# Transposes evacuated eight at a time instead of four in an eight-core attention and feed-forward kernel

## The chip, the cores and the metric

The kernel runs on all 8 cores of one Trainium2 chip. Each core works alone on its own share: core c takes batch c // 2 and half c % 2 of the sequence, and no data passes between cores. The metric is the device time of one execution in microseconds (us), that of the slowest core.

## What is computed

One "sandwich" layer on x of shape (4, 8192, 1024): a global attention block, then a stack of six local-attention and feed-forward layers, each block wrapped in a layer norm and a residual. Cut to what matters:

```python
def _L0_attn_ref(x, W_spin, b_spin, W_global, W_J, beta):
    s = x @ W_spin.T + b_spin
    global_influence = mean(s, axis=1) @ W_global.T
    scores = (s @ W_J.T) @ s.T / 32
    return tanh(beta * (s + global_influence + softmax(scores) @ s))

def _L0_ffn_ref(x, ...):
    for i in range(6):
        # 16 heads of 64, windows of 256 keys looking one window back, rotary q and k
        x = attn_layer(shift_tokens(x), Wqkv[i], ...) + x
        # layer norm, 1024 -> 2 x 2730, a * gelu(gate), 2730 -> 1024
        x = ffn_layer(shift_tokens(x), ln_g[i], ln_b[i], W1[i], b1[i], W2[i], b2[i]) + x
    return x

x = x + layernorm(_L0_attn_ref(layernorm(x), ...))
x = x + layernorm(_L0_ffn_ref(layernorm(x), ...))
```

## The kernel before

A tile is 128 rows of x. A core holds 64 tiles and computes 50 of them. All instructions go into per-engine lists in the order in which the Python code makes them; each engine works its list strictly in that order, and semaphores tie the lists together. Nothing is reordered later.

The stages, in order:

- **s stage** (64 tiles): layer norm, transpose of the tile (call at L571), product with W_spin, store of s to HBM.
- **Global attention** (10 groups g of 5 query tiles): for a group, 5 query tiles are transposed (L641) and multiplied by W_J. Then 16 blocks of 4 key tiles follow. Each block transposes its 4 key tiles by four calls in a row (L693, 8 sources each), and then does 5 query steps: scores (L706, 8 matmuls of 512 columns), maximum, exp, a transpose of the 4 probability pieces (L733, with `group=MB`, which is 4), and the product with s (L744). After the 16 blocks comes an epilogue on DVE and ACT.
- **Six layers**, each four sweeps over 50 tiles: attention (`attn_tile`), first and second part of the first feed-forward product (`f1a_tile`, `f1b_tile`), and the second product (`f2_tile`).

What the change touches is the helper `tbatch`, through which nearly all transposes go. It takes a list of sources (blocks of 128 columns, or 64 for the heads of q and k). For each group of `group` sources it has TensorE transpose them one after the other into one of two halves of a PSUM region, `pTb[0]` and `pTb[1]`, 1024 bf16 values wide each, and then has one copy on ACT (L437) move the whole group to SBUF. The halves alternate within one call, and each call begins with half 0 (`gidx = 0`). `guard` remembers the last copy out of each half; the first transpose of a group waits for it. With `scale2` (only in `f1a_tile`) the copy is a multiplication on DVE (L444) followed by an addition in place (L448).

The calls, with their numbers of sources:

| call | stage | sources | calls in all | what waits for it |
|---|---|---|---|---|
| L571 | s stage | 8 | 64 | W_spin matmuls L578 |
| L641 | query tiles of a group | 8 | 50 | W_J matmuls L655 |
| L693 | key tiles of a block | 8 | 640, four in a row | score matmuls L706 |
| L733 | probabilities | 4, `group=MB` | 800 | matmuls L744 |
| L886 | attention, input tile | 8 | 300 | QKV matmuls L896 |
| L987 | attention, q heads | 16 | 300 | L994 |
| L990 | attention, k heads | 16 | 300 | L994, a DVE operation |
| L1088 | attention output | 8 | 300 | Wo matmuls L1093 |
| L1161 | f1a, with `scale2` | 8 | 300 | matmuls L1190 |
| L1243 | f2 | 20 | 300 | L1248 and then matmuls L1257 |
| L1248 | f2, `group=1` | 1, twice a tile | 600 | matmuls L1257 |

Of the kernel before, what the change touches and what calls it, by code (L numbers as in the profile page):

```python
# [217 lines left out]
def build_program(cfg):  # L218
# [51 lines left out]
    def pe(fn, waits=(), drain=False):  # L270
        return P.op("pe", fn, waits, cPE, drain)

    def dve(fn, waits=(), drain=False):
        return P.op("dve", fn, waits, cDVE, drain)

    def act(fn, waits=(), drain=False):
        return P.op("act", fn, waits, cACT, drain)
# [134 lines left out]
    pTb = [pS.ap().bitcast(BF16)[:, 2048:3072],  # L412
           pS.ap().bitcast(BF16)[:, 3072:4096]]

    def tbatch(srcs, dstf, rows=128, pin=128, pewaits=(), group=4,
               scale2=None, ee="act"):
        ev = None
        gidx = 0
        first = True
        for i0 in range(0, len(srcs), group):  # L420
            n = min(group, len(srcs) - i0)
            b = gidx % 2
            gidx += 1
            w = list(pewaits) if first else []
            first = False
            if guard["b%d" % b] is not None:
                w.append(guard["b%d" % b])
            for k in range(n):
                tk = pe(lambda e, i=i0 + k, k=k, b=b, rows=rows, pin=pin:
                        e.transpose(pTb[b][0:rows, pin * k:pin * (k + 1)],  # L430
                                    srcs[i](), ident[0:pin, 0:pin]),
                        waits=w if k == 0 else [])
            psrc = (lambda b=b, rows=rows, n=n, pin=pin:
                    pTb[b][0:rows, 0:n * pin].rearrange("p (a w) -> p a w", a=n))
            if scale2 is None:
                if ee == "act":
                    ev = act(lambda e, i0=i0, n=n, psrc=psrc: e.copy(  # L437
                        dstf(i0, n), psrc()), waits=[tk])
                else:
                    ev = dve(lambda e, i0=i0, n=n, psrc=psrc: e.tensor_copy(  # L440
                        dstf(i0, n), psrc()), waits=[tk])
            else:
                s1f, s2f = scale2
                ev = dve(lambda e, i0=i0, n=n, psrc=psrc, s1f=s1f: e.tensor_tensor(  # L444
                    dstf(i0, n), psrc(),
                    s1f(i0, n).rearrange("p (a u) -> p a u", u=1)
                    .broadcast_to([128, n, 128]), ALU.mult), waits=[tk])
                ev = dve(lambda e, i0=i0, n=n, s2f=s2f: e.tensor_tensor(  # L448
                    dstf(i0, n), dstf(i0, n),
                    s2f(i0, n).rearrange("p (a u) -> p a u", u=1)  # L450
                    .broadcast_to([128, n, 128]), ALU.add), drain=True)
            guard["b%d" % b] = ev
        return ev
# [105 lines left out]
    for j in range(NS):  # L559
# [9 lines left out]
                                                scale=small[:, 8:9]), waits=[nm])  # L569
        war_xin[sl] = lnt  # L570
        tv = tbatch([lambda i=i: lnT[:, 128 * i:128 * (i + 1)] for i in range(8)],  # L571
                    lambda i0, n: lnTT[:, 128 * i0:128 * (i0 + n)]
                    .rearrange("p (a w) -> p a w", a=n), pewaits=[lnt])
# [29 lines left out]
        pewaits=[cast])  # L603
# [27 lines left out]
    for g in range(NW // QG):  # L631
        for qt in range(QG):
            sl = qt % 2
            lw = [war_sst[sl]] if war_sst[sl] else []
            if g == 0 and qt < 2:
                lw.extend(snap("st_s0", "st_s1"))
            ldq = sp(lambda e, g=g, qt=qt, sl=sl: e.dma_start(
                sstr[sl][:, 0:D], ds[(g * QG + qt) * 128:(g * QG + qt + 1) * 128, :]),
                "sst%d" % sl, waits=lw)
            sqT3 = sqT.rearrange("p (i w) -> p i w", i=8)  # L640
            ev = tbatch([lambda i=i, sl=sl: sstr[sl][:, 128 * i:128 * (i + 1)]  # L641
                         for i in range(8)],
                        lambda i0, n, qt=qt, sqT3=sqT3: sqT3[:, i0:i0 + n,
                                                            128 * qt:128 * (qt + 1)],
                        pewaits=[ldq] + ([war_sqT] if war_sqT else []))
            war_sst[sl] = ev
# [25 lines left out]
        for mb in range(NS // MB):  # L672
# [14 lines left out]
            srcs = []  # L687
# [4 lines left out]
            for sl4 in range(MB):  # L692
                stv = tbatch(srcs[8 * sl4:8 * (sl4 + 1)],  # L693
                             lambda i0, n, sl4=sl4, sTm3=sTm3:
                             sTm3[:, i0:i0 + n, 128 * sl4:128 * (sl4 + 1)],
                             pewaits=([ldb] + ([im] if mb == 0 else []))
                             if sl4 == 0 else [ldb])
            war_sst[ssl] = stv
            for qt in range(QG):
# [20 lines left out]
                if prev_ptk is not None:  # L720
# [16 lines left out]
                             pewaits=[pact], group=MB)  # L737
# [657 lines left out]
```

How the kernel before makes its waits and increments, by code:

```python
            def body(e):  # L188
                for fn, waits, inc, v, drain in self.streams[ename]:
                    for (ch, val) in waits:
                        m = remap.get(ch.name)
                        if m is not None:
                            val = m[val]
                        e.wait_ge(ch.sem, val)
                    if drain:
                        e.drain()
                    ins = fn(e)
                    if inc is not None:
                        m = remap.get(inc.name)
                        if m is None or v in m:
                            if ins is None:
                                ins = e.nop()
                            ins.then_inc(inc.sem, inc.step)
```

## Time and profile before

| | us |
|---|---|
| time before, median of 2 runs | 71975.81 (71880.12 to 72071.51) |
| the profiled execution | 71973.77 |
| its span, slowest core (core 4) | 71972.2 |
| spans of the eight cores | 71696.8 to 71972.2 |

| engine | busy us | share of the span |
|---|---|---|
| TensorE matmuls (PE) | 31187.5 | 43% |
| DVE | 20830.1 | 29% |
| ACT | 14113.7 | 20% |
| GpSimd (POOL) | 1340.2 | 2% |

The mean granted clock of TensorE was 0.65 of full speed. PE, DVE and ACT add to 92% of the span. In a timeline row, the first number is the start in us, the second the length in us of the x instructions that were merged, and the bracket tells how long the engine had been idle and what released it. PEld is the weight load, which overlaps PE.

### The profile page before, as it was taken

Reading aid. Unit: us, or ns where it says so; the run is one execution under the profiler, and the core shown is the slowest. Engines: PE = TensorE matmul, PEld = TensorE weight load, DVE = VectorE, ACT = ScalarE, POOL = GpSimd, SP = SyncE. Lnnn points to the kernel's source line nnn. Section 1 sums busy time; section 2 is a strip of 40 time slices with the busy share of each in tenths; the row PEclk is TensorE's granted clock in tenths of the full one; section 3 lists DMA queues with packets and bytes.
Section 4 is the critical chain, followed back from the end, with each engine's and each line's share of the span. In section 5 each row is a group of like instructions: output and inputs, shape, how many; then the busy total and the mean of one; then the engine's idle time right before and its main releaser. Section 6 shows DMA issues by size and latency. Waiting matters only on the chain.

```text
span 71972.2 us, 534891 instructions; the slowest of 8 cores (71696.8 to 71972.2 us)
## 1 busy us (share of the span) xinstructions
PE 31187.5 (43%) x152356; PEld 14990.8 (21%) x152356; DVE 20830.1 (29%) x52906; ACT 14113.7 (20%) x29113; POOL 1340.2 (2%) x2502
## 2 busy tenths in 40 slices
PE   4555554333455333463334543334633345433345
PEld 1222221111122111121111221111211112211122
DVE  3222222333322333313333223333133332233332
ACT  1222222222112222112221122221122211222111
POOL 0000000000000000000000000000000000000000
PEclk6666666555676555775556765567755567655677
DMA  1000001000111000120001110001200011100011
GB/s 39 26 24 27 23 26 33 14 14 14 35 46 52 14 14 22 40 70 14 14 14 36 50 47 14 14 24 39 69 14 14 14 38 55 39 14 14 27 38 70
DMA packets 773841, 2173.03 MB, mean 30 GB/s; under 512 B 90710, under 2 KB 206000, under 8 KB 769072
## 3 DMA queue, kind: packets, MB, share of 16 engines
q1 hardware_dynamic: 473648, 1188.64, 5.2%
q0 software_dynamic: 297344, 950.17, 4.5%
q8 instruction: 1328, 21.76, 0.1%
q14 instruction: 1521, 12.46, 0.1%
HBM read 1741.68 MB, written 673.13 MB: 34 GB/s over the span
## 4 chain that ended last, share of the span: by engine, by line
PE 41%; DVE 20%; ACT 15%; issue 10%; DVEq 8%; DMA 5%; POOL 0%; another core or an unknown queue 0%; ACTq 0%; SPq 0%; POOLq 0%
DVEq L196 8%; PE ps_pD L1257 5%; ACT sb_arena L1044 5%; PE ps_pD L744 4%; ACT sb_arena L437 3%; PE ps_pA L896 3%; DMA sb_arena<-xA 3%; PE ps_pS L430 3%; PE ps_pA L1190 3%; PE ps_pB L896 3%; PE ps_pS L1011 2%; PE ps_pD L1093 2%; DVE ps_pS L1020 2%; PE ps_pS L1190 2%; PE ps_pB L1196 2%
## 5 line engine op out<-in xcount | busy, mean ns | idle before, releaser
L430 PE MATMUL ps_pS<-sb_ident,sb_arena 128*128 128x128 bf16 (+1 forms) x32632 | 3969.4, 279 | 20334.7 <-DVE sb_arena L968 6130.6
L430 PEld LDWEIGHTS ps_pS<-sb_ident,sb_arena 128*128 128x128 bf16 (+1 forms) x32632 | 2823.9, 131 | 22040.2 <-issue 21958.1
L437 ACT COPY sb_arena<-ps_pS 128x512 bf16<-128x512 bf16 (+3 forms) x6808 | 3538.8, 557 | 16834.5 <-PE ps_pS L430 16739.1
L1060 PE MATMUL ps_pA<-sb_ident,sb_arena 128*128 128x128 bf16 x7200 | 958.0, 304 | 9215.9 <-ACT sb_arena L1044 9215.9
L1044 ACT ACTIVATE sb_arena<-ps_pS,sb_small,sb_rq 128x384 bf16<-128x384 f32 x4800 | 3157.7, 667 | 8322.3 <-DVE sb_small L1033 8322.2
L1257 PE MATMUL ps_pD<-sb_arena 128*128 128x512 bf16 (+1 forms) x13200 | 3611.2, 436 | 185.7 <-ACT sb_arena L437 185.7
L1204 ACT ACTIVATE sb_arena<-sb_scrA 128x512 bf16<-128x512 f32 (+1 forms) x1800 | 1048.2, 582 | 12805.3 <-DVE sb_scrA L1201 12805.2
L1020 DVE TENSOR_TENSOR ps_pS<-ps_pS,sb_arena 128x1024 f32<-128x1024 f32 x1200 | 1478.6, 1232 | 5602.6 <-PE ps_pS L1011 5602.6
L917 DVE TENSOR_REDUCE sb_small<-sb_scrD 128x16 f32<-128x1024 bf16 x300 | 365.9, 1220 | 9407.8 <-ACT sb_scrD L915 9407.8
L744 PE MATMUL ps_pD<-sb_arena 128*128 128x512 bf16 x6400 | 2752.7, 607 | 750.8 <-ACT sb_arena L437 750.8
L1190 PE MATMUL ps_pA<-sb_arena 128*128 128x512 bf16 x4800 | 2100.2, 617 | 2163.4 <-DMA sb_arena<-xnT 1365.6
L1060 PEld LDWEIGHTS ps_pA<-sb_ident,sb_arena 128*128 128x128 bf16 x7200 | 673.2, 134 | 9500.7 <-issue 9500.7
L896 PE MATMUL ps_pA<-sb_arena 128*128 128x512 bf16 x7200 | 2257.9, 470 | 798.8 <-ACT sb_arena L902 267.1
L896 PE MATMUL ps_pB<-sb_arena 128*128 128x512 bf16 x7200 | 1830.7, 400 | 801.4 <-ACT sb_arena L902 267.3
L1028 DVE TENSOR_REDUCE sb_small<-ps_pS 128x4 f32<-128x1536 f32 x1200 | 2109.7, 1758 | 191.0 <-DVE ps_pS L1023 191.0
L1190 PE MATMUL ps_pS<-sb_arena 128*128 128x512 bf16 x4800 | 1473.6, 463 | 1528.4 <-DVE sb_arena L1212 1528.4
L750 DVE SCALAR_TENSOR_TENSOR sb_arena<-sb_arena,sb_small,ps_pD 128x1024 f32<-128x1024 f32 x800 | 1024.1, 1280 | 3822.0 <-PE ps_pD L744 3800.6
L1011 PE MATMUL ps_pS<-sb_kTr,sb_arena 64*128 64x128 bf16 x14400 | 1742.1, 308 | 521.7 <-DVE sb_arena L994 521.7
L1257 PEld LDWEIGHTS ps_pD<-sb_arena 128*128 128x128 bf16 (+1 forms) x13200 | 1386.3, 108 | 2370.0 <-issue 1481.3
L1076 PE MATMUL ps_pD<-sb_vring,sb_arena 128*128 128x64 bf16 x14400 | 957.9, 238 | 2089.9 <-ACT sb_arena L1068 2089.9
L1093 PE MATMUL ps_pD<-sb_arena 128*128 128x512 bf16 x4800 | 1634.4, 515 | 296.6 <-ACT sb_arena L437 296.6
L1201 DVE TENSOR_TENSOR sb_scrA<-ps_pB,sb_arena 128x512 f32<-128x512 f32 x600 | 414.9, 691 | 4448.7 <-PE ps_pB L1196 4448.7
(209 smaller groups left out, 43387.7 us busy)
## 6 DMA issues: line engine op xcount, KB each, us to landing
sb_xin<-xB SPq DMA_DIRECT2D x600, 512.0 KB, 4.7
sb_arena<-mscr SPq DMA_DIRECT2D x300, 682.5 KB, 4.5
sb_arena<-s_hbm SPq DMA_DIRECT2D x160, 1024.0 KB, 5.5
sb_xin<-xA SPq DMA_DIRECT2D x300, 512.0 KB, 4.0
xB<-sb_xo_sb POOLq DMA_DIRECT2D x300, 512.0 KB, 5.3
xA<-sb_xo_sb POOLq DMA_DIRECT2D x250, 512.0 KB, 2.9
mscr<-sb_arena POOLq DMA_DIRECT2D x300, 384.0 KB, 2.8
mscr<-sb_arena POOLq DMA_DIRECT2D x300, 298.5 KB, 3.0
```

What stands on the lines that cost most here:

```text
L196: e.drain()
L430: e.transpose(pTb[b][0:rows, pin * k:pin * (k + 1)], srcs[i](), ident[0:pin, 0:pin]),
L437: ev = act(lambda e, i0=i0, n=n, psrc=psrc: e.copy(dstf(i0, n), psrc()), waits=[tk])
L744: pvm = pe(lambda e, ck=ck, ch2=ch2, ssl=ssl: e.matmul(pD[:, 512 * ch2:512 * (ch2 + 1)], PT_a[:, 128 * ck:128 * (ck + 1)], sstr[ssl][:, D ...
L896: mm = pe(lambda e, pp=pp, ch=ch, k=k: e.matmul(pp[:, :], lnT[:, 128 * k:128 * (k + 1)], wqkv[:, 3 * D * k + 512 * ch: 3 * D * k + 512 * ( ...
L1011: smm = pe(lambda e, hh=hh, h0=h0, ck=ck, slot=slot, src_qT=src_qT: e.matmul(pS[:, 512 * hh + 128 * ck: 512 * hh + 128 * (ck + 1)], src_qT ...
L1020: dve(lambda e, mk=mk: e.tensor_tensor(rps()[:, :, 0:256], rps()[:, :, 0:256], brd(mk[:, 0:256], 4, 256), ALU.add), waits=[smm, ld4], drai ...
L1028: dve(lambda e: e.reduce_max(mx4, rps()[:, :, 0:384], AX.X), waits=[ms2], drain=True)
L1044: pacts.append(act(lambda e, hh=hh, h0=h0: e.activation(P_sb[:, 384 * hh:384 * (hh + 1)], pS[:, 512 * hh:512 * hh + 384], AF.Exp, bias=sma ...
L1093: wm = pe(lambda e, ch=ch, k=k: e.matmul(pD[:, 512 * ch:512 * (ch + 1)], aT_sb[:, 128 * k:128 * (k + 1)], wo[:, D * k + 512 * ch: D * k + ...
L1190: mma = pe(lambda e, ppa=ppa, k=k, cw0=cw0, wc=wc: e.matmul(ppa[:, 0:wc], lnT[:, 128 * k:128 * (k + 1)], wbuf[:, wstride * k + cw0: wstrid ...
L1257: mm = pe(lambda e, ch=ch, k=k, rows=rows: e.matmul(pD[:, 512 * ch:512 * (ch + 1)], mT_sb[0:rows, 128 * k:128 * k + 128], w2[0:rows, D * k ...
```

## The change

The default of `group` in `tbatch` goes from 4 to 8. The whole diff:

```diff
-    def tbatch(srcs, dstf, rows=128, pin=128, pewaits=(), group=4,
+    def tbatch(srcs, dstf, rows=128, pin=128, pewaits=(), group=8,
                scale2=None, ee="act"):
```

A call with 8 sources is now one group: eight transposes into half 0 and one operation over 1024 columns, where it was four into half 0, four into half 1 and two operations over 512. A call with 16 sources is two groups instead of four. L1243 has groups of 8, 8 and 4 in halves 0, 1 and 0, where it had five groups of 4. Eight blocks of 128 bf16 values fill a half exactly. L733 and L1248 pass their own `group` and stay as they are. The number of transposes does not change; the copies at L437 go from 8008 to 4854, and L444 and L448 from 600 to 300 each.

## Rows read from the trace of the kernel before

**Rows 1.** The page: busy time by engine, and the chain that ended last.
```profile
PE 31187.5 (43%) x152356; PEld 14990.8 (21%) x152356; DVE 20830.1 (29%) x52906; ACT 14113.7 (20%) x29113; POOL 1340.2 (2%) x2502
...
PE 41%; DVE 20%; ACT 15%; issue 10%; DVEq 8%; DMA 5%; POOL 0%; another core or an unknown queue 0%; ACTq 0%; SPq 0%; POOLq 0%
```
**Rows 2.** Groups by line: busy us, mean ns of one, idle time before, its releaser.
```profile
L437 ACT COPY sb_arena<-ps_pS 128x512 bf16<-128x512 bf16 (+3 forms) x6808 | 3538.8, 557 | 16834.5 <-PE ps_pS L430 16739.1 <-issue 3.8
...
L1084 DVE TENSOR_TENSOR sb_arena<-ps_pD,sb_rinvb 128x1024 bf16<-128x1024 f32 x300 | 367.5, 1225 | 1246.1 <-PE ps_pD L1076 1246.1
```
**Rows 3.** Timeline, attention tile: the call at L886, and a copy of 768 columns.
```profile
15015.46 1.01 PE L430 MATMUL ps_pS<-sb_ident,sb_arena 128*128 128x128 bf16 x8 [10.32 <-DMA sb_arena<-xA]
15016.14 1.07 ACT L437 COPY sb_arena<-ps_pS 128x512 bf16<-128x512 bf16 x2 [16.89 <-PE ps_pS L430]
...
15017.35 1.01 PE L896 MATMUL ps_pA<-sb_arena 128*128 128x512 bf16 x2 [0.88 <-ACT sb_arena L437]
...
15074.37 0.80 ACT L1066 COPY sb_arena<-ps_pA 128x768 bf16<-128x768 bf16 x1 [1.89 <-PE ps_pB L1060]
```
**Rows 4.** Windows: length, busy us (x) of PE, PEld, DVE, ACT, POOL, granted clock, DMA, GB/s.
```profile
1459.00:12500.00 11041.00, 6105.76 (x22648) 2401.33 (x22648) 2864.39 (x7312) 2270.28 (x4920) 63.91 (x120) 0.67 0.08 26
12500.00:18530.00 6030.00, 1983.15 (x12763) 1177.03 (x12763) 1865.62 (x4280) 1437.61 (x2998) 83.68 (x157) 0.59 0.06 15
...
31402.00:32240.00 838.00, 619.19 (x2921) 265.39 (x2920) 79.23 (x116) 157.44 (x333) 28.22 (x53) 0.82 0.29 97
```
**Rows 5.** Timeline, one query step: the L733 transposes at the full clock, and their copy.
```profile
5036.33 0.38 PE L430 MATMUL ps_pS<-sb_ident,sb_arena 128*128 128x128 bf16 x4 [2.65 <-ACT sb_small L726]
...
5036.81 0.59 ACT L437 COPY sb_arena<-ps_pS 128x512 bf16<-128x512 bf16 x1 [0.71 <-PE ps_pS L430]
```
**Rows 6.** Timeline, the first transposes of three f2 tiles that follow each other.
```profile
31418.85 0.62 PE L430 MATMUL ps_pS<-sb_ident,sb_arena 128*128 128x128 bf16 x8
...
31435.60 0.62 PE L430 MATMUL ps_pS<-sb_ident,sb_arena 128*128 128x128 bf16 x8
...
31453.11 0.62 PE L430 MATMUL ps_pS<-sb_ident,sb_arena 128*128 128x128 bf16 x8
```
**Rows 7.** Timeline, one key block: transposes, six of eight copies, then scores.
```profile
5024.48 1.06 PE L430 MATMUL ps_pS<-sb_ident,sb_arena 128*128 128x128 bf16 x8
...
5026.62 3.49 ACT L437 COPY sb_arena<-ps_pS 128x512 bf16<-128x512 bf16 x6 [0.33 <-PE ps_pS L430]
...
5028.55 0.87 PE L430 MATMUL ps_pS<-sb_ident,sb_arena 128*128 128x128 bf16 x8 [0.34 <-ACT sb_arena L437]
...
5030.35 3.33 PE L706 MATMUL ps_pB<-sb_arena 128*128 128x512 bf16 x8 [0.93 <-ACT sb_arena L437]
```
**Rows 8.** By line, the widest copy-like ACT operation: min/median/max ns.
```profile
L567 ACT ACTIVATE sb_arena<-sb_xin,sb_small x64: 1239/1239/1241, 89.4 to 1379.6; 128x1024 bf16<-128x1024 f32 x64
```
**Rows 9.** Timeline, attention tile: copies of q and k heads.
```profile
15057.33 1.06 ACT L437 COPY sb_arena<-ps_pS 64x512 bf16<-64x512 bf16 x2 [0.36 <-PE ps_pS L430]
...
15059.57 1.03 PE L430 MATMUL ps_pS<-sb_ident,sb_arena 128*64 128x128 bf16 x8 [1.85 <-DVE sb_arena L983]
...
15061.69 1.06 ACT L437 COPY sb_kTr<-ps_pS 64x512 bf16<-64x512 bf16 x2 [0.36 <-PE ps_pS L430]
```
**Rows 10.** Timeline, f1a tile: first and last of the four DVE operations.
```profile
19026.72 0.69 DVE L444 TENSOR_TENSOR sb_arena<-ps_pS,sb_lng 128x512 bf16<-128x512 bf16 x1 [2.66 <-PE ps_pS L430]
...
19028.86 0.69 DVE L448 TENSOR_TENSOR sb_arena<-sb_arena,sb_lnb 128x512 bf16<-128x512 bf16 x1
```
**Rows 11.** Timeline, f2 tile: first copies, the fifth copy, and L1257.
```profile
22003.87 0.70 PE L430 MATMUL ps_pS<-sb_ident,sb_arena 128*128 128x128 bf16 x8
...
22004.40 1.07 ACT L437 COPY sb_arena<-ps_pS 128x512 bf16<-128x512 bf16 x2 [14.05 <-PE ps_pS L430]
...
22006.89 0.59 ACT L437 COPY sb_arena<-ps_pS 128x512 bf16<-128x512 bf16 x1 [0.17 <-PE ps_pS L430]
...
22009.21 1.01 PE L1257 MATMUL ps_pD<-sb_arena 128*128 128x512 bf16 x2 [0.60 <-ACT sb_arena L437]
```

## Prediction

> **What bounds the kernel now.** I read the page first. PE is busy 43% of the span, DVE 29% and ACT 20%, 92% together, and the chain that ended last goes through all three: 41% PE, 20% DVE, 15% ACT [rows 1]. No engine is the bound; the kernel is a chain in which mostly one engine works at a time. So the length of each handover from TensorE to the copy and back counts, and the busy sum of ACT doesn't.
>
> The groups by line show that the copy at L437 was waited into place by the transposes (L430): of 16834.5 us of idle time ahead of it, 16739.1 us ended with L430 [rows 2]. The reader is to see that ACT stands ready when the transposes end.
>
> The timelines give the handovers. In an attention tile eight transposes start at 15015.46, the first copy starts 0.68 later, both copies are over at 15017.21, and L896 starts 0.14 after that [rows 3]. The first copy starts when four transposes are done, so the last four run under it. This overlap is what the change takes away inside a group of eight.
>
> **Prices.** TensorE's clock stands at one of two levels, 1.2 GHz (low) or 2.4 GHz (full), and the mean granted share was 0.67 in global attention, 0.59 in the first attention sweep and 0.82 in a stretch of f2 [rows 4]: mostly low in attention, mostly full in f2. At the low clock eight transposes take 1.01 us and the first copy starts 0.68 after the first transpose [rows 3]. At the full clock four take 0.38 and the copy starts 0.48 after [rows 5], and eight take 0.62 [rows 6]. So the last transpose's end is followed by the copy after 0.10. Waiting for eight instead of four moves the copy by about 0.43 at the low clock (1.01 + 0.10 against 0.68) and 0.24 at the full one. After a copy PE goes on 0.14 later (15017.21 to 15017.35) in most places, 0.24 later at L706 (5030.11 to 5030.35) [rows 3, 7].
>
> The profile has no copy of 1024 columns from PSUM. A copy of 512 takes 0.59 [rows 5], one of 768 takes 0.80 [rows 3]: 0.21 for 256 columns, so about 1.01 for 1024. Two copies of 512 back to back take 1.07, as they overlap by 0.11 [rows 3]. The merged copy therefore saves 0.06. Bounds: 0.80, the narrower copy, from below, and 1.24 from above, an f32 read of 1024 with scale and bias pointers [rows 8]. I take 1.01, as the two copy rows lie on a line with it.
>
> The Trainium skill bears on this in "Perfetto Trace Analysis", section "Optimizing Scalar/DVE Operations". It says that each Scalar operation carries a fixed access overhead, about 51 ns on PSUM, so grouping helps a saturated engine; and that where the engine is not saturated but makes bubbles on others, "breaking up instructions may allow work to be completed sooner". The second half speaks against this change, and the trace agrees that ACT is not saturated (20%) [rows 1]. By its 51 ns alone, over some 2550 merged copies, the estimate would be 130 us faster; by the rule of breaking up, slower. The sum below doesn't use either.
>
> **The change, call by call.**
>
> *Single calls of eight, L571, L886, L1088.* TensorE waits for everything before and PE waits for the copy after. Each gets 0.43 − 0.06 = 0.37 longer at the low clock, at which all of these calls stand in the rows I read (x8 in 1.01). 600 calls in attention: +222 us. 64 in the s stage: +24 us. At the full clock it would be 0.18, or 108 and 12.
>
> *Key blocks, L693.* Here lies most. Before, 32 transposes and 8 copies ran through two alternating halves from 5024.48 to 5030.35, 5.87 us, the copies nearly without a gap (six in 3.49) [rows 7]. Now each call is one group and each call begins with half 0, so the four calls all use half 0: the eight transposes of the next call wait for the copy of the call before. Half 1 lies idle, and copy and transposes no longer overlap. A call costs 1.01 + 0.10 + 1.01 + 0.14 = 2.26 at the low clock and 1.86 at the full one. The rows show the first eight slow (1.06) and the later ones fast (0.87 with the wait in it). I take the first and the fourth call as slow, since by the fourth the block has been mostly idle, and the two between as fast: 2.26 + 1.86 + 1.86 + 2.26 + 0.10 for the longer way to L706 = 8.34. That is +2.5, and L706's 8 matmuls, which took 3.33, may fall wholly into the low clock (8 x 512 columns at 1.2 GHz are 3.41, with 0.2 of filling about 3.6), another 0.2. So +2.7 a block, 160 blocks: +432 us. Bounds: +1.7 (all four calls fast, 7.54) and +3.5 (all slow, 9.14, and L706 too).
>
> *Query tiles, L641.* The same serial order, in 10 groups; the first copy waits for the epilogue, the later calls for loads of s. Two serial calls at the front and one longer call at the end make about 1 us a group, an estimate: +10 us.
>
> *q and k heads.* 16 sources, two groups, both halves in use. Before, from 15059.57 the copies ended at 15062.75. Now the first copy starts at +1.11, the two copies of 1.01 overlap by 0.1 and end at +3.03, against +3.18. That is −0.15 on the path to L994 for k, −45 us in 300 tiles. For q it is hidden: its copies ended at 15058.39 and k's transposes wait until 15059.57 for DVE [rows 9]; if DVE were 1.2 us faster it would be worth another 45.
>
> *f1a.* Four DVE operations of 0.69 end at 19029.55, 2.83 after the first started [rows 10]. A DVE operation of this kind over 1024 columns takes 1.225 [rows 2], so two take 2.53 with a gap of 0.08; but they start 0.43 later. Together +0.13, 300 tiles: +39 us. At the full clock −0.06, −18 us.
>
> *f2.* Before, the fifth copy ended at 22007.48, 3.61 after the first transpose [rows 11]. Now: first copy at +0.76 (0.53 plus 0.24 at the full clock), ending at +1.77; the second group is in half 1 and ready, ending at +2.68; the third needs half 0 from +1.91, is ready in time and ends at +3.17. That is −0.44, 300 tiles: −132 us. The two single transposes behind it stay as they are.
>
> Loads: no DMA moves in any queue. The key loads are issued a block ahead and f2's loads a tile ahead, so both stay hidden. In attention the x loads follow the store of the tile before, so the tile is serial and its added time is not hidden by anything.
>
> Sum: 432 + 24 + 10 + 222 − 45 + 39 − 132 = +550 us. The profiled execution took 71973.77 with a span of 71972.2, which is 2 us below the median of the runs. So 71975.8 + 550 = **72,525 us**, 0.8% slower. This measurement can tell about 2% from no change, so the verdict would be "same".
>
> **The rivals.**
>
> *A: the clock eats or gives back the small terms.* Three f2 tiles in a row took 16.75 and 17.51 us with the same instructions and equally fast first transposes [rows 6]: which clock the 44 matmuls meet is worth 0.76 us, more than the change's 0.44. So f2 may save nothing (+132) or 1.2 us a tile (−228 more), and attention may get back its 177 by a better clock. The times are 72,660 and, with both gains, 72,120. Chance 15% for one of the ends, within 2% either way.
>
> *B: a wide copy out of PSUM is dear.* If 1024 columns cost 1.24 as in [rows 8], each of some 2550 merged copies on the path (640 + 64 + 50 + 600 + 600 + 600) adds 0.23: +590, 73,110 us. For 2% slower it must cost 1.36. Against it speaks the line through 512 and 768. Chance 7%.
>
> *C: not slower.* If something else held PE and the later start of the copy were free, only the saved fixed costs would be left. The line through 512 and 768 leaves 0.16 for a copy of no columns, so 2550 x 0.16 = 408, and 90 from f1a's DVE (0.30 a tile): 71,480 us. It decides from the point where less than 0.1 of the 0.43 is on the path. Against it: PE starts 0.14 after the copy in every place I read. The half of the Trainium skill's rule that speaks for grouping would lead here. Chance 5%.
>
> **How the numbers follow.** Forecast 73%, A 15%, B 7%, C 5%. Low end: 1.7 a block (272), the single calls at the full clock (108 + 12), −45, −18, −132 gives +197, 72,170; with part of A 72,100. High end: 3.5 a block (560), 24, 10, 177, 39 and nothing saved in f2 gives +810; with copies at 1.07 instead of 1.01 (+153) 72,940, and somewhat of B: 73,100. Outside are most of C and the end of B and A, under 2 in 10. Faster by over 2%: 1%. Slower by over 2% (73,415): only the end of B, 4%. The rest 95%.
>
> **What would show it.** The x8 group of L430 followed by a copy 128x1024 that starts about 1.1 after the first transpose and lasts 1.01. In a key block, four such pairs without overlap, L706 about 8.3 after the first transpose, and pTb's second half unused. L896 2.2 after the first transpose instead of 1.89. f2: L1257 4.9 after instead of 5.34. L437 4854 times. Wrong it would be if the copy lasted much over 1.1, if the key block grew by under 1.7 or over 3.5, or if query steps of untouched code changed their length through the clock by more than a few tenths each.

## The result, and the profile after

| | before | after |
|---|---|---|
| median us | 72033.5 (71880 to 72218, 10 runs) | 72830.6 (72555 to 72999, 11 runs) |
| profiled span of core 4, us | 71972.2 | 72805.9 |
| mean granted clock of core 4 | 0.649 | 0.639 |

The change makes the kernel slower: the ratio is 1.0103 with a 95% interval of 1.0083 to 1.0122, some 800 us. That is clear of no change by its interval, and within 2%.

Where it went is seen from the stages. Each number is the mean over the eight cores of one profiled execution, from the first matmul of one stage to that of the next (the first stage counts from the start of the span, the last to its end); "attention", "f1" and "f2" are the sums of six sweeps.

| stage, us | before | after | difference |
|---|---|---|---|
| s stage | 1417 | 1417 | 0 |
| global attention | 11049 | 11473 | +424 |
| attention sweeps | 36308 | 36711 | +403 |
| f1a and f1b | 16992 | 17146 | +154 |
| f2 | 6064 | 6009 | -55 |

The differences add to 926 us, more than the 800 between the medians, and the last two are uncertain. In the one execution before, in which every core runs the same instructions, the cores lie up to 350 us apart in f1 and up to 335 in f2, against 42 in global attention. So +154 and -55 can't be put down to the change.

All readings below of the kernel before and after are of core 4, which was the slowest before and 50 us from it after. The groups by line, busy us and mean ns of one, then the idle time ahead and what ended it, after:

```profile
L896 PE MATMUL ps_pA<-sb_arena 128*128 128x512 bf16 x7200 | 2319.8, 480 | 916.9 <-ACT sb_arena L437 374.5 <-ACT sb_arena L905 275.3 <-ACT sb_arena L902 267.0
L1093 PE MATMUL ps_pD<-sb_arena 128*128 128x512 bf16 x4800 | 1684.4, 528 | 406.4 <-ACT sb_arena L437 406.4
```

and the same two of the kernel before:

```profile
L896 PE MATMUL ps_pA<-sb_arena 128*128 128x512 bf16 x7200 | 2257.9, 470 | 798.8 <-ACT sb_arena L902 267.1 <-ACT sb_arena L905 267.0 <-ACT sb_arena L437 264.7
L1093 PE MATMUL ps_pD<-sb_arena 128*128 128x512 bf16 x4800 | 1634.4, 515 | 296.6 <-ACT sb_arena L437 296.6
```

The idle time ahead of them that ended with the copy L437 grew by 110 us each in 300 tiles, 0.37 a tile: the handover, as foreseen. But the matmuls themselves, which nobody touched, also take longer on average: 480 against 470 ns, and 528 against 515. This is the part that the prediction left out.

The timeline of one key block after, first PE and then ACT, answers to [rows 7]:

```profile
5596.20 1.06 PE L430 MATMUL ps_pS<-sb_ident,sb_arena 128*128 128x128 bf16 x8
5598.50 1.01 PE L430 MATMUL ps_pS<-sb_ident,sb_arena 128*128 128x128 bf16 x8 [1.25 <-ACT sb_arena L437]
5600.76 1.01 PE L430 MATMUL ps_pS<-sb_ident,sb_arena 128*128 128x128 bf16 x8 [1.25 <-ACT sb_arena L437]
5603.02 1.01 PE L430 MATMUL ps_pS<-sb_ident,sb_arena 128*128 128x128 bf16 x8 [1.25 <-ACT sb_arena L437]
5605.39 1.01 PE L706 MATMUL ps_pA<-sb_arena 128*128 128x512 bf16 x2 [1.35 <-ACT sb_arena L437]
...
5597.35 1.01 ACT L437 COPY sb_arena<-ps_pS 128x1024 bf16<-128x1024 bf16 x1 [4.77 <-PE ps_pS L430]
5599.61 1.01 ACT L437 COPY sb_arena<-ps_pS 128x1024 bf16<-128x1024 bf16 x1 [1.25 <-PE ps_pS L430]
```

Transposes and copy take turns exactly, 2.26 us a call. The copy of 1024 columns takes 1.01 us. All four calls of this block have transposes at the low clock of 1.2 GHz (1.01 for eight), where before the first eight took 1.06 and the last eight 0.87, a wait among them [rows 7]. The block is 9.19 us long from the first transpose to L706, against 5.87. In the trace, 98 of the 160 blocks are as long as this one; the other 62 take 8.2 to 8.9 us.

Two attention tiles after show the other cost. The first is 24567 us into the span, the second is the next tile:

```profile
24567.11 3.57 PE L896 MATMUL ps_pA<-sb_arena 128*128 128x512 bf16 x8 [1.25 <-ACT sb_arena L437]
24571.57 3.57 PE L896 MATMUL ps_pB<-sb_arena 128*128 128x512 bf16 x8 [0.89 <-ACT sb_arena L902]
24576.03 3.57 PE L896 MATMUL ps_pA<-sb_arena 128*128 128x512 bf16 x8 [0.89 <-ACT sb_arena L902]
24580.49 1.89 PE L896 MATMUL ps_pB<-sb_arena 128*128 128x512 bf16 x8 [0.89 <-ACT sb_arena L905]
...
24692.11 3.57 PE L896 MATMUL ps_pA<-sb_arena 128*128 128x512 bf16 x8 [1.25 <-ACT sb_arena L437]
24696.61 1.89 PE L896 MATMUL ps_pB<-sb_arena 128*128 128x512 bf16 x8 [0.93 <-ACT sb_arena L902]
```

A group of eight QKV matmuls takes 3.57 us at 1.2 GHz and 1.89 at 2.4 GHz. In the second of the two tiles the clock rises after the first group, in the first only after the third: 3.4 us for the same instructions. I call the one with three slow groups a slow tile (three or more of the six groups over 3 us). Counted in the traces, there are 36 slow tiles of 300 before in the mean of the cores (16 to 50), and 74 after (64 to 86).

The clock did not only take. In the s stage the call at L571 also grew by 0.37 us a tile, 24 us in 64 tiles, and the stage stayed at 1417 us. The second of its two bursts of matmuls, which nobody touched, became faster by as much. The first line is before, the second after:

```profile
L578 PE MATMUL ps_pB<-sb_arena 128*128 128x512 bf16 x512 | 197.7, 557 | 0.0
L578 PE MATMUL ps_pB<-sb_arena 128*128 128x512 bf16 x512 | 173.3, 501 | 0.0
```

### The profile page after: what moved, and what is told of

Read it like the earlier page. It is cut to its first block, busy times and chain, and to the rows that moved or that the text cites. A ratio compares the mean times of both kernels' runs of the same rounds, so it can differ in the third digit from the quotient of the medians.

```text
span 72855.8 us, 522065 instructions; the slowest of 8 cores (72659.4 to 72855.8 us)
## 1 busy us (share of the span) xinstructions
PE 30794.3 (42%) x150492; PEld 15175.3 (21%) x152356; DVE 20768.1 (29%) x52306; ACT 13806.8 (19%) x25959; POOL 1340.1 (2%) x2502
## 4 chain that ended last, share of the span: by engine, by line
PE 41%; DVE 20%; ACT 15%; issue 10%; DVEq 7%; DMA 5%; POOL 0%; another core or an unknown queue 0%; ACTq 0%; SPq 0%; POOLq 0%
DVEq L196 7%; PE ps_pD L1257 5%; ACT sb_arena L1044 4%; PE ps_pD L744 4%; PE ps_pS L430 4%; ACT sb_arena L437 4%; PE ps_pA L896 3%; DMA sb_arena<-xA 3%; PE ps_pA L1190 3%; PE ps_pB L896 3%; PE ps_pS L1011 2%; PE ps_pD L1093 2%; DVE ps_pS L1020 2%; PE ps_pS L1190 2%; PE ps_pB L1196 2%
## 5 line engine op out<-in xcount | busy, mean ns | idle before, releaser
L430 PEld LDWEIGHTS ps_pS<-sb_ident,sb_arena 128*128 128x128 bf16 (+1 forms) x32632 | 3001.2, 139 | 21969.2 <-issue 21969.2
L437 ACT COPY sb_arena<-ps_pS 128x1024 bf16<-128x1024 bf16 (+4 forms) x4254 | 3295.3, 796 | 17917.2 <-PE ps_pS L430 17916.9
L1257 PE MATMUL ps_pD<-sb_arena 128*128 128x512 bf16 (+1 forms) x12900 | 3826.7, 463 | 282.6 <-ACT sb_arena L437 282.6
L744 PE MATMUL ps_pD<-sb_arena 128*128 128x512 bf16 x6240 | 2653.8, 601 | 814.3 <-ACT sb_arena L437 814.3
L896 PE MATMUL ps_pA<-sb_arena 128*128 128x512 bf16 x7194 | 2299.0, 477 | 919.1 <-ACT sb_arena L437 376.8
L896 PE MATMUL ps_pB<-sb_arena 128*128 128x512 bf16 x6906 | 1858.6, 408 | 831.3 <-ACT sb_arena L902 281.4
L1257 PEld LDWEIGHTS ps_pD<-sb_arena 128*128 128x128 bf16 (+1 forms) x13200 | 1453.9, 114 | 2606.8 <-issue 2353.6
L1093 PE MATMUL ps_pD<-sb_arena 128*128 128x512 bf16 x4500 | 1579.3, 527 | 520.0 <-ACT sb_arena L437 520.0
```

Source lines behind the costliest of these rows:

```text
L430: e.transpose(pTb[b][0:rows, pin * k:pin * (k + 1)], srcs[i](), ident[0:pin, 0:pin]),
L437: ev = act(lambda e, i0=i0, n=n, psrc=psrc: e.copy(dstf(i0, n), psrc()), waits=[tk])
L744: pvm = pe(lambda e, ck=ck, ch2=ch2, ssl=ssl: e.matmul(pD[:, 512 * ch2:512 * (ch2 + 1)], PT_a[:, 128 * ck:128 * (ck + 1)], sstr[ssl][:, D ...
L896: mm = pe(lambda e, pp=pp, ch=ch, k=k: e.matmul(pp[:, :], lnT[:, 128 * k:128 * (k + 1)], wqkv[:, 3 * D * k + 512 * ch: 3 * D * k + 512 * ( ...
L1093: wm = pe(lambda e, ch=ch, k=k: e.matmul(pD[:, 512 * ch:512 * (ch + 1)], aT_sb[:, 128 * k:128 * (k + 1)], wo[:, D * k + 512 * ch: D * k + ...
L1257: mm = pe(lambda e, ch=ch, k=k, rows=rows: e.matmul(pD[:, 512 * ch:512 * (ch + 1)], mT_sb[0:rows, 128 * k:128 * k + 128], w2[0:rows, D * k ...
```

## The experiments

Three questions were open: does the key block's cost come from the one half or from the wide copy; do the parts add; and why are untouched matmuls slower? The theory for the last is **G**: TensorE idles longer directly ahead of a burst, and the clock then rises later in it. Its rival is **P**: only the length of the tile decides, by where in the clock's ups and downs the burst falls, and any change of the tile's length by as much would do the same.

The columns of this table are stage means as above; "slow" is the mean number of slow tiles, "QKV" and "Wo" the mean us of the 48 matmuls of L896 and the 16 of L1093, over the eight cores.

The stage means and the ratios don't rest on the same executions. A ratio compares a kernel with the kernel before as it ran beside it; the stage rows are single traces, set against the one trace of the kernel before (71,974 us). Beside experiments 1 to 4 the kernel before had a median of 71,882 us, beside 5 to 7 of 71,981, and beside 8 and 9 of 71,596. So the rows of experiments 8 and 9 can be lower by some 380 us in all for a reason that is not their edit. Why the kernel before was faster there was not looked for; its mean granted clock was 0.657 where its trace has 0.651.

| kernel | global attention | attention | f1 | f2 | slow | QKV | Wo |
|---|---|---|---|---|---|---|---|
| before | 11049 | 36308 | 16992 | 6064 | 36 | 17.99 | 5.32 |
| after | 11473 | 36711 | 17146 | 6009 | 74 | 18.49 | 5.52 |
| 1, halves alternate, 8 | 10749 | 36718 | 17027 | 5659 | 70 | 18.49 | 5.51 |
| 2, 8 in key blocks only | 11463 | 36307 | 16985 | 5984 | 41 | 17.97 | 5.29 |
| 3, 8 in L886, L1088 only | 11065 | 36802 | 16971 | 6018 | 86 | 18.55 | 5.55 |
| 4, 8 in f2 only | 11054 | 36289 | 16952 | 5963 | 34 | 17.94 | 5.32 |
| 5, halves alternate, 8 where groups follow | 10753 | 36263 | 16921 | 5609 | 27 | 17.92 | 5.38 |
| 6, before + 0.75 us DVE | 11067 | 36679 | 17041 | 6101 | 29 | 18.18 | 5.66 |
| 7, as 3 + idle time filled | 11079 | 36393 | 16988 | 6029 | 0 | 17.28 | 5.53 |
| 8, halves alternate, 4 | 11046 | 36263 | 16876 | 5716 | 35 | 17.89 | 5.27 |
| 9, as 5 + idle time filled | 10727 | 36000 | 16877 | 5431 | 0 | 17.26 | 5.17 |

**1. Both halves in turn.** The kernel after, with this edit in `tbatch` (`guard` also gets the entry `"half": 0`):

```diff
-            b = gidx % 2
+            b = guard["half"]
+            guard["half"] = 1 - b
```

> The kernel after the change, but the half of the PSUM region alternates from one group to the next across calls, instead of starting at half 0 in each call. Theory H (one half): the key block grew from 5.86 to 9.19 us because its four calls all use half 0. With both halves in turn the copies of 1.01 follow each other with 0.1 of overlap while the next eight transposes run in the other half: 1.11 to the first copy at the low clock, 1.01 + 3 x 0.91 of copies, 0.24 to L706, so about 5.1 us. 160 blocks x 4.1 = 650 us less than the kernel after, about +150 against the kernel before (ratio 1.002). Rival W (wide copies or the low clock make the block long): the block stays above 8 us and the time within 200 us of the kernel after (ratio 1.008 to 1.011).

Measured: ratio to the kernel before 0.9987, interval 0.9972 to 1.0002, where the change alone has 1.0103 and 1.002 was expected. The key block:

```profile
5722.77 1.87 PE L431 MATMUL ps_pS<-sb_ident,sb_arena 128*128 128x128 bf16 x16 [0.93 <-DVE sb_arena L668]
5725.03 1.59 PE L431 MATMUL ps_pS<-sb_ident,sb_arena 128*128 128x128 bf16 x16 [0.40 <-ACT sb_arena L438]
5728.21 1.02 PE L707 MATMUL ps_pA<-sb_arena 128*128 128x512 bf16 x4 [1.59 <-ACT sb_arena L438]
...
5723.88 1.93 ACT L438 COPY sb_arena<-ps_pS 128x1024 bf16<-128x1024 bf16 x2 [39.87 <-PE ps_pS L431]
5726.14 1.93 ACT L438 COPY sb_arena<-ps_pS 128x1024 bf16<-128x1024 bf16 x2 [0.33 <-PE ps_pS L431]
```

Sixteen transposes now run without a stop, and two copies take 1.93. The block is 5.18 us in the median, less than the 5.86 before. Theory H holds and W falls: in a block with two halves the wide copy costs nothing, the block is even 0.7 us shorter. The one half was the whole cost of the block. Attention stayed at 36718, so its loss is a separate one. f2 fell by 350 us against the kernel after, which I had not expected (experiment 8).

**2. Wide groups in the key blocks alone.**

```diff
-                             if sl4 == 0 else [ldb])
+                             if sl4 == 0 else [ldb], group=8)
```

> The kernel before, with groups of 8 only in the key blocks (L693). Theory H: global attention grows by 420 to 450 us as it did in the kernel after (11066 to 11487 us on core 4), everything behind it stays: ratio 1.006. Rival: the parts do not add, and the sweeps behind change their clock too: the six layers move by more than 100 us.

Measured: ratio 1.0072 (1.0049 to 1.0095). By stage, global attention grew by 414 us, as in the kernel after (424), and the stages behind moved by -1, -7 and -80 us, which is within the spread between cores. By stage the parts add. By the ratios this can't be said: experiments 2 and 3 have 1.0072 each, together more than the 1.0103 of the whole change, whose savings in f2 and in the heads don't make up for all of that; intervals of 0.2% to either side leave room for both readings.

**3. Wide groups in the two single calls of attention alone.** `group=8` in the calls at L886 and L1088.

> The kernel before, with groups of 8 only in the two single calls of the attention tile (L886 and L1088). Theory S (sum of handovers alone): 2 x 0.37 x 300 = +220 us, ratio 1.003, and the 48 QKV matmuls keep their mean of 9.73 us after the first call. Theory C (the clock in the matmuls behind adds to it): the QKV stretch grows by 0.3 to 0.6 us a tile in the mean, more tiles than 49 of 300 have three slow groups of eight, and the whole is +310 to +430 us, ratio 1.004 to 1.006.

Measured: ratio 1.0072 (1.0051 to 1.0093), a little over what either theory gave. Attention grew by 494 us, of which the handovers are 220 (2.26 against 1.89, and 2.37 against 2.00). QKV grew by 0.56 us a tile and Wo by 0.23, together 237 us; slow tiles rose from 36 to 86. C holds and S falls: the clock in the matmuls behind costs about as much again as the handover itself. Whether it is the longer gap that does it is asked in experiments 6 and 7, for the QKV matmuls; for those of Wo see experiment 6.

**4. Wide groups in f2 alone.**

> The kernel before, with groups of 8 only in f2 (L1243). Theory S: the stretch from the first transpose to L1257 falls by 0.36 us in the median and the tile period with it, -108 us. Theory C: the period of an f2 tile stays within 0.1 us of 17.34 (core 4), as the clock takes back what the copies save.

Measured in one execution (71,923 us): the stretch from the first transpose to L1257 fell from 5.26 to 4.91 in the median (core 4). The tile's length, the mean of the first five sweeps, was 17.39 on core 4 (17.36 before), and fell from 17.87 to 17.12 on core 2. The stage fell by 101 us in the mean, but it also fell by 80 and 46 in experiments 2 and 3, which change nothing in f2. And on core 4 of this trace the median length of a tile is 16.4 us in one sweep and 18.2 in another, with the same instructions. So this doesn't tell C and S apart.

**5. The better version.** The halves alternate, and `group=8` stands only where several groups follow each other (L693, L987, L990, L1243).

> The halves alternate across calls as in the first experiment, and groups of 8 stand only where several groups follow each other: key blocks (L693), q and k heads (L987, L990) and f2 (L1243). The single calls of 8 (L571, L641, L886, L1088, L1161) keep groups of 4. From the stages of the first experiment against the kernel before: global attention -300 us, f2 -300 to -400 us, q and k heads 0.14 x 300 = -42 us; the single calls and the matmuls behind them in attention cost nothing. Together -640 to -740 us, ratio 0.990 to 0.991. The rival: the gain in f2 was the clock of that run and not the alternation; then about -400 us, ratio 0.9945.

Measured: ratio 0.9899 (0.9877 to 0.9922), as expected. The trace has 300 us less in global attention, 450 in f2, 70 in f1 and 45 in attention; it is 164 us below the median of its runs, so these add to more than the 1.0% of the ratio. In attention the kernel keeps the 1.89 of the single calls and has 27 slow tiles.

**6. A longer tile with the transposes untouched.** Ahead of L939:

```diff
+        for _ in range(3):
+            dve(lambda e: e.tensor_scalar(small[:, 124:125], small[:, 24:25],
+                                          1.0, None, ALU.mult), drain=True)
```

> The kernel before, with three more tiny DVE operations (128x1, each waits for the one before) in each attention tile ahead of L939, 15 us after the QKV matmuls. No transposition is changed. The tile should take 3 x 0.25 = 0.75 us longer from L915 to L968. Theory G (the longer idle time of TensorE directly ahead of L896 keeps its clock low for longer): the number of tiles with three slow groups of QKV matmuls stays at the 16 to 51 of 300 per core of the kernel before. Theory P (only the tile's length against the clock's own rhythm decides): the number moves to over 60 or under 16 on most cores.

Measured in one execution (72,346 us): 14 to 45 slow tiles a core, 29 in the mean. So the length of the tile doesn't make the slow tiles. But the tile of core 4 grew by 1.17 us, not 0.75: 0.72 is the added DVE work, 0.14 is in QKV and 0.31 in the stretch of the Wo matmuls, whose mean rose from 515 to 538 ns. P is not nothing. Tiles with two slow groups of QKV became three times as frequent (24 to 72 of 300 in the mean), and QKV grew by 0.19 us in the mean of the cores, a third of what experiment 3 added. Wo grew by 0.34, more than the 0.23 of experiment 3, with the gap ahead of it unchanged at 0.99 us. For the Wo matmuls it is therefore not shown that the gap made them slower in the kernel after; the length of the tile is enough.

**7. The idle time filled.** Experiment 3, and behind the eight transposes of L886 (shortened: the first of the new ones also waits for its half to be free, and `keep` is 8 at L886 and 0 elsewhere):

```diff
+            for k in range(keep):
+                pe(lambda e, i=i0 + k, k=k, b=b: e.transpose(
+                    pTb[1 - b][:, 128 * k:128 * (k + 1)], ident[:, :], ident[:, :]),
...
```

> As the kernel with groups of 8 in L886 and L1088 only, plus eight transposes of the identity into the unused half right behind the eight real ones of L886, so TensorE works while it would wait for the copy; they end before the copy does, and nobody reads them. Theory G (idle time ahead of L896 is the cause): tiles with three slow groups fall from 69 to 100 of 300 per core to 50 or less, and the QKV stretch by 0.4 us or more a tile (from 18.4 to 18.6 us). Theory P: both stay as in the third experiment.

Measured in one execution (72,086 us): no slow tile on any core, QKV 17.28 us.

```profile
24063.71 1.01 PE L430 MATMUL ps_pS<-sb_ident,sb_arena 128*128 128x128 bf16 x8 [10.35 <-DMA sb_arena<-xA]
24064.52 1.06 PE L434 MATMUL ps_pS<-sb_ident 128*128 128x128 bf16 x8
24065.97 2.96 PE L901 MATMUL ps_pA<-sb_arena 128*128 128x512 bf16 x8 [0.40 <-ACT sb_arena L442]
24069.81 1.89 PE L901 MATMUL ps_pB<-sb_arena 128*128 128x512 bf16 x8 [0.89 <-ACT sb_arena L907]
```

L434 are the added transposes. TensorE's idle time ahead of the QKV matmuls is 0.40 instead of 1.25, while the handover still takes 2.26. The clock rises within the first group or right after it, in all 300 tiles. For this burst it is shown that what TensorE does in the gap decides: work there removes the slow tiles and 1.27 us a tile of matmul time, while the handover stays at 2.26. The slow tiles also go with the idle time directly ahead of QKV in all kernels: 27 to 41 in the six with 0.88 us, 70 to 86 in the three with 1.25, none in the two where it is filled. What stays open is whether the shorter idle time counts or the larger amount of work in front of the burst, sixteen transposes instead of eight.

**8. Alternating halves alone, groups of 4.**

> The kernel before with groups of 4 everywhere; only the halves alternate across calls. What it tells apart: how much of the fifth experiment comes from the alternation alone. In calls of 8 and 16 the halves alternate as before (two or four groups a call), so key blocks, attention and f1a stay as they are. In f2 five groups and two single transposes now use the halves in turn, so the two single ones no longer wait for the copy just before them: if that is the larger part of the 1.1 us by which the stretch from the first transpose to L1257 fell (5.26 to 4.18), this kernel has 4.6 to 4.7 us there and is 100 to 200 us faster than the kernel before, ratio 0.997 to 0.9985. If the wide groups are the larger part, the stretch stays over 4.9 us.

Measured: ratio 0.9989 (0.998 to 0.9998), 76 us by the medians, less than the 100 to 200 expected. In f2, from the first transpose to L1257, the kernels have, in the median on core 4: before 5.26, wide groups alone 4.91, alternation alone 4.50, both 4.18. So alternation is 0.76 of the 1.1 us, somewhat more than expected. Its cause is seen in the transposes at the end of the call. Before (the first tile of [rows 6]), L1248's two single transposes and the group before them all stand in half 0, and each waits for the copy just before:

```profile
31421.27 0.38 PE L430 MATMUL ps_pS<-sb_ident,sb_arena 128*128 128x128 bf16 x4 [0.34 <-ACT sb_arena L437]
31422.48 0.22 PE L430 MATMUL ps_pS<-sb_ident,sb_arena 128*128 128x128 bf16 x1 [0.82 <-ACT sb_arena L437]
31423.19 0.22 PE L430 MATMUL ps_pS<-sb_ident,sb_arena 128*42 128x128 bf16 x1 [0.50 <-ACT sb_arena L437]
```

With the halves in turn the first of the two runs on with the last group:

```profile
31409.41 0.71 PE L431 MATMUL ps_pS<-sb_ident,sb_arena 128*128 128x128 bf16 x5 [0.34 <-ACT sb_arena L438]
31410.65 0.23 PE L431 MATMUL ps_pS<-sb_ident,sb_arena 128*42 128x128 bf16 x1 [0.53 <-ACT sb_arena L438]
```

0.76 x 300 is 228 us. The stage row shows 348 less in f2 and 164 less in the other stages, 512 in all, where the medians side by side show 76: most of this is the difference between the executions that is named above the table. That the kernel gained less than the 228 us of the shorter stretches is not explained.

**9. Experiment 5 with the idle time filled.** Seven transposes of the identity into PSUM behind the real ones of L886 and L1088.

> The kernel of the fifth experiment plus seven transposes of the identity into PSUM that nobody reads, right behind the real ones of L886 and of L1088, while TensorE waits for the copies. Theory G (TensorE's idle time ahead of a burst keeps its clock low in the burst): as in the seventh experiment no attention tile has three slow groups of QKV matmuls and the stretch of 48 falls from about 18.0 to 17.3 us, -200 us; behind L1088 the 16 Wo matmuls get the full clock sooner in some tiles, 0 to -100 us. Ratio to the kernel before 0.985 to 0.988. Rival: with groups of 4 the stretch is as short as it can be and the extra transposes bring nothing: 0.990 as in the fifth experiment, or more.

Measured: ratio 0.9851 (0.9833 to 0.9869), the fastest of all. No slow tile, QKV 17.26, Wo 5.17 (5.38 in experiment 5). Attention is 263 us shorter than in experiment 5, and the two bursts account for it: (0.66 + 0.21) x 300 = 261. The other stages, which nothing touched, are also shorter: f2 by 178, f1 by 44 and global attention by 26. The kernel before was 385 us faster beside this experiment than beside the fifth, so this need not be an effect of the edit; by the two ratios the filling is worth 0.5%, some 350 us. In the lines of L896 and L1093 (here L902 and L1099), the idle time that the copy L437 (here L438) ends is what was filled: it is gone from the first, and 73.5 us in the second, where the kernel before has 296.6:

```profile
L902 PE MATMUL ps_pA<-sb_arena 128*128 128x512 bf16 x7200 | 2126.8, 449 | 575.1 <-ACT sb_arena L908 267.1 <-ACT sb_arena L911 267.0
L1099 PE MATMUL ps_pD<-sb_arena 128*128 128x512 bf16 x4800 | 1567.6, 499 | 73.5 <-ACT sb_arena L438 73.5
```

## Why the prediction was right where it was, and where it was off

The measured median of 72,831 us lies in the range, and the way was as forecast. The handovers, the copy and the one half were right as mechanisms and in size; the forecast of 550 us was short of 800 by a third, because of the clock in attention. That the range held all the same is in part luck: its upper end was made of slower key blocks, dearer copies and nothing saved in f2, and had no term for slower QKV matmuls. Step by step, with core 4's numbers:

- **The wide copy** was priced at 1.01 us from the line through 512 and 768 columns; it takes 1.01. Rival B falls. The delay of 1.11 from the first transpose to the copy is 1.11 (5598.50 to 5599.61), and L896 starts 2.26 after the first transpose (24564.85 to 24567.11), as worked out.
- **Single calls.** L886: 1.89 to 2.26, L1088: 2.00 to 2.37, each +0.37 as predicted. L571 the same, but not its 24 us: the second L578 burst of each tile became faster, 24.4 us in all (197.7 to 173.3), and the stage did not grow.
- **q and k heads.** -0.14 against -0.15 predicted.
- **f1a.** +0.13 predicted, +0.13 measured (3.66 to 3.79, median). The stages f1a and f1b together moved by more, +154 us in the mean of the cores but +14 on core 4; experiments 1 and 3 show 35 and -21. The cores of a single execution lie further apart than that, and I don't explain it.
- **f2.** -0.44 predicted, -0.36 measured in the median. The row taken as the base [rows 11] belonged to a tile somewhat slower than most: 5.34 to L1257 where the median is 5.26, and 5.16 in the first tile of [rows 6]. The stage shows 55 us of the 132, inside rival A and inside the spread between cores.
- **Key blocks.** The step that failed is "the two between as fast". In 98 of the 160 blocks all four calls run at the low clock, the bound "all slow" of 9.14. TensorE is idle there for 1.25 of each 2.26 us. In experiment 1, where it is idle for 0.40 between two runs of sixteen transposes, the second sixteen take 1.59 instead of 1.87; this fits, but no run shows that the idle time is the reason. The block is +3.33 us in the median and +3.07 in the mean, 492 us, against the 432 forecast for blocks and L706 together. The query steps of the same stage gave back some 80 us, so the stage met the sum of 442 (422 on core 4) by two errors of opposite sign.
- **The sum for attention** is where most of the missing time is: +403 us against 177 forecast. The three handovers gave +0.60 a tile, as worked out (0.59); the tile grew by 1.33. QKV took 0.48 more and Wo 0.17, untouched instructions, for which the sum had no term. Rival A named the clock, as something that may give time back. That happened in the s stage and in the query steps; in attention the clock went the other way. For the QKV matmuls, experiments 3 and 7 show that they get slower with a longer gap ahead of them and faster when it is filled, and 6 that the length of the tile alone makes no slow tiles but up to a third of their growth. For Wo the cause stays open between the gap and the length. The sign is no rule for every burst: in the s stage a burst behind a later start got faster, and nothing was run to find out why.

The Trainium skill says in "TensorE: Matmul & The Clock Gate", section "HAM oscillation — how this bites in real kernels", that waits for DMA between bursts of matmuls make each burst begin at the low clock, and that a loop arranged so that TensorE stays warm is faster. The traces agree with the first half: in the kernel before, the first group of QKV matmuls is slow in all 300 tiles of every core, behind a wait of some 10 us for the DMA of x. With the gap filled it is no longer over 3 us in 60 of the 300.

## What to carry to other kernels

In a chain of transpose, copy and matmul, a wider copy saves almost nothing (0.06 us for two merged into one here) and gives up the overlap (0.43 us); it pays only where the next group has another buffer to go to. Ahead of a change of group size, follow which buffer each call begins with: here the alternation restarted in every call. Letting it run on was worth little with groups of 4 (0.9989) and much with groups of 8 (from 1.0103 to 0.9987); with the single calls left at groups of 4 the two together gave 0.9899. And don't take the matmuls behind a handover as fixed: in attention their clock cost about as much again as the handover, in the s stage it gave the handover back. Where a trace shows a burst that starts slow behind a known gap, filling the gap is cheap to try: here transposes that nobody reads left the handover as it was and took 1.27 us off 48 matmuls.

## What was not expected of the hardware

- The clock of the QKV matmuls went with the 0.4 us of TensorE directly ahead of them: with an idle time of 1.25 instead of 0.88 us, tiles that are 3.4 us slower became twice as frequent (36 to 74 or 86 of 300).
- Transposes of a constant, read by nobody, are enough to change that: eight of them (experiment 7) removed all slow tiles.
- The same instructions of f2 take a different time in each sweep and on each core: 16.4 to 18.2 us a tile in the sweep medians of core 4 in experiment 4.
- One thing that looks like hardware is the trace. On cores 0 and 6 some handovers seem 0.38 us longer than on the other six, in both kernels: 2.38 against 2.00 us behind L1088, and 6.24 against 5.86 for the key block before. On these two cores one matmul record is missing in each tile and each key block: they have 4500 records of L1093 instead of 4800, and 6240 of L706 instead of 6400. The weight load ahead of L1093 starts 2.00 us after the first transpose on them too. The Wo column of the table is a little low for the same reason, in every row alike.
